# Experts' gate by the hyperbolic tangent, four sines in one step, eight accumulating transfers, gated tiles in halves

## The chip, the cores and the metric

One core of one Trainium2 chip runs the kernel. The metric is the device time of one execution in microseconds; lower is better.

## The reference, cut to what matters

Two layers of attention and feed-forward on 2 x 1024 tokens of width 256. The diff acts on the first layer's experts, on the kernel of the state-space convolution that is computed beside them, and on the centring of the experts' weights.

```python
# first layer's feed-forward: 8 experts, top 2 of them for each token
comb = (one_hot(topk_idx, E) * topk_val[..., None]).sum(axis=-2)
for e in range(E):
    h = einsum('btd,hd->bth', x, W1[e]) + b1[e]
    a, b = split(h, 2, axis=-1)
    g = a * sigmoid(b)
    eo = einsum('bth,dh->btd', g, Wo) + bo
    out = out + eo * comb[..., e:e + 1]
...
# second layer: kernel of the convolution
powers = exp(dtA[:, :, None] * arange(L))          # dtA is complex
K = 2.0 * einsum('dn,dnl->dl', dC, powers).real
```

## The kernel before

Five engines run in streams of their own, held together by semaphores. The first attention works in 32 units of 128 tokens by 8 heads; beside it GpSimd issues 16 accumulating transfers that add minus the last row of each expert's weights to its other rows. Then the 4096 chosen (token, expert) rows, sorted by expert, pass in 39 tiles: GpSimd gathers a tile, TensorE turns and multiplies it, ScalarE takes the sigmoid, VectorE multiplies, GpSimd scatters the result. Among these tiles, in a rhythm of eight, the convolution's kernel is made in four chunks: angles on VectorE, sines and exponentials on ScalarE, the exponentials' input on GpSimd, products on TensorE. After that the gated tiles come back from memory in four blocks of four tiles, VectorE weighs and adds the two of each token, TensorE turns the sum and projects it down, and the second attention begins with the scores of its first tile.

Of the kernel before, what the change touches and what calls it, by code (L numbers as in the profile page):

```python
# [88 lines left out]
def build(nc, d, out, last="F"):  # L89
    ctx = ExitStack()  # L90
    with ctx:
# [224 lines left out]
        def load(eng, dst, src, signal):  # L316
            eng.dma_start(dst, src).then_inc(s[signal], 16)
# [50 lines left out]
        def _(sp):  # L368
# [43 lines left out]

            sp.wait_ge(s["own_a"], 2)
            sp.dma_start(scr_w.rearrange("o (r n) -> (o r) n", n=D), lastw[:]).then_inc(s["wB_in"], 16)
            sp.wait_ge(s["w1_centred"], 16 * KD * NE)
            load(sp, w1all[P - 1:P, KD - 1, :, :].rearrange("p e n -> p (e n)"), d["b1e"].rearrange("e n -> (e n)").rearrange("(o n) -> o n", o=1),
                 "w1all_in")
            sp.wait_ge(s["b1r_ready"], 3)
# [23 lines left out]
            if "C" in stages:  # L442

                sp.wait_ge(s["k_sb"], 2 * KCH)
                for j in range(4):
                    sp.dma_start(scr_k.rearrange("(a b) n -> a b n", b=R)[:, :, j * NS:(j + 1) * NS],
                                 KT[32 * j:32 * j + 32, :, :]).then_inc(s["k_out"], 16)
                sp.wait_ge(s["xbA"], NT)
                for i in range(2):
                    sp.wait_ge(s[f"gs{i}"], 16 * ((ST + 1 - i) // 2))  # L450

                def load_gated(i):
                    for k in range(NSEL):
                        rowsb = scr_g[(k * NT + 4 * i) * P:(k * NT + 4 * i + 4) * P, :]
                        load(sp, yg[i][:, k, :, :], rowsb.rearrange("(t p) n -> p t n", p=P), f"gy{i % 2}")

                for tiles, signal in ((slice(0, 1), "gy_first"), (slice(1, 2), "gy1"), (slice(2, 4), "gy0")):
                    for k in range(NSEL):
                        rowsb = scr_g[k * NT * P:(k * NT + 4) * P, :].rearrange("(t p) n -> p t n", p=P)
                        load(sp, yg[0][:, k, tiles, :], rowsb[:, tiles, :], signal)  # L460

                sp.wait_ge(s["prepC_v"], 4)
                sp.wait_ge(s["gy1"], 32)
                load_gated(1)

                sp.wait_ge(s["gy0"], 32)
                load_gated(2)

                sp.wait_ge(s["gy1"], 64)
                sp.wait_ge(s["sum_ready"], 4)  # L470
                load_gated(3)
                sp.wait_ge(s["k_out"], 64)
                load(sp, KL, scr_k.rearrange("(k p) n -> p k n", p=P), "k_in")
                load(sp, DF, d["c_dftf"].rearrange("(k p) n -> p k n", p=P), "k_in")

                load(sp, FX, d["c_dftx"].rearrange("p (a b) -> p a b", b=P), "dfx_in")

                sp.wait_ge(s["ks_ps"], 8)
                load(sp, w1, chunked("L1_xattn_W1", KD), "w2_in")
                load(sp, w2, chunked("L1_xattn_W2", HID1 // P), "w2_in")  # L480
# [17 lines left out]
        def _(pe):  # L498
# [305 lines left out]
            if "C" in stages:  # L804
# [27 lines left out]
                for T in range(NT + 1):  # L832
                    if T < NT:
                        pe.wait_ge(s["sum_ready"], T + 1)
                        if T >= 2:
                            pe.wait_ge(s["sumT_sb"], T - 1)
                        for f in range(4):
                            ins = pe.transpose(ps[:, 4 + T % 2, f * P:(f + 1) * P], G[:, T % 2, f * P:(f + 1) * P], ident[:])  # L838
                        ins.then_inc(s["sumT_ps"], 1)
                    if T:  # L840
                        n = T - 1
                        pe.wait_ge(s["sumT_sb"], n + 1)
                        if n >= 2:
                            pe.wait_ge(s["xB_done"], n - 1)
                        for f in range(4):
                            ins = mm(ps[:, 6 + n % 2, 0:D], GT[:, n % 2, f, :], wof[:, f, :], f == 0, f == 3)
                        ins.then_inc(s["oB_ps"], 1)
                    if T == NT - 3:
                        turn_u(0)
                        turn_u(1)  # L850
                    elif T == NT - 1:
                        scores(0)

                def b1_folded(first, end):
# [281 lines left out]
        def _(a):  # L1136
# [83 lines left out]
            for S in range(NU + LAG):  # L1220
# [8 lines left out]
                if S < NU:  # L1229
# [13 lines left out]
                            put_z(1, 1, 7)  # L1243
                    if S == 3:
                        put_q(1, 0, 7)
                    if S == 8:
                        a.wait_ge(s["wB_in"], 16 * WB_IN)
                        own.done(a.activation(lastw[:], lastw[:], ACT.Copy, scale=-1.0))
                    if (S - LATE) % 8 == 2 and j:
# [26 lines left out]
            if "B" in stages:  # L1276
# [40 lines left out]
                for st in range(max(ST, KOFF + KCH * KPARTS + 2)):  # L1317
                    if st < ST:
                        u = st
                        a.wait_ge(s["h_ps"], u + 1)  # L1320
                        if u >= 2:
                            a.wait_ge(s["g_ready"], u - 1)
                        a.activation(sig[:, u % 2, :], bank(2 * (u % 2) + 1), ACT.Sigmoid).then_inc(s["sig_ready"], 1)  # L1323
                        if u + 2 < ST:
                            put_x(u + 2)
                    c, part = (st - KOFF) // KPARTS, (st - KOFF) % KPARTS
                    if 1 <= c <= KCH and part < 2:

                        a.wait_ge(s["k_ps"], 2 * (c - 1) + part + 1)
                        rowsk = slice(64 * part, 64 * part + 64)  # L1330
                        copy(KT[rowsk, :, (c - 1) * 16:c * 16].rearrange("p b c -> p c b"),
                             ps[rowsk, 7, :].rearrange("p (c b) -> p c b", b=R)).then_inc(s["k_sb"], 1)
                    if 0 <= c < KCH and part in (1, 2):

                        i = part - 1
                        a.wait_ge(s["k_trig"], 2 * c + 1 + i)
                        own.done(a.activation(tk[2 * i], tk[2 * i], ACT.Sin, scale=two_pi))
                        a.activation(tk[2 * i + 1], tk[2 * i + 1], ACT.Sin, scale=-two_pi, bias=halfpi[:])\
                            .then_inc(s["k_sin"], 1)
                    if 0 <= c < KCH and part == 3:  # L1340
                        a.wait_ge(s["kv_arg"], 2 * c + 2)
                        for mag in (Pr, Qr):
                            a.activation(mag, mag, ACT.Exp).then_inc(s["mag_ready"], 1)
            if "C" in stages:
# [25 lines left out]
                for T in range(NT):  # L1370
                    if T == NT - 2:
                        put_uT(0)
                        put_uT(1)
                    a.wait_ge(s["sumT_ps"], T + 1)
                    if T >= 2:
                        a.wait_ge(s["oB_ps"], T - 1)
                    copy(GT[:, T % 2, :, :].rearrange("p f c -> p (f c)"), bank(4 + T % 2)).then_inc(s["sumT_sb"], 1)
                    if T >= TB + 4:
                        norm_u(0, 2 * (T - TB - 4))
                        norm_u(0, 2 * (T - TB - 4) + 1)  # L1380
# [8 lines left out]
                        a.wait_ge(s["maskC"], 3)  # L1389
                    copy(AT[0:S2, T * P:(T + 1) * P], ps[0:S2, 4, 0:P]).then_inc(s["AT_sb"], 1)  # L1390

                put_scores(0)
                for n in range(NT + 1):
                    if n < NT:
                        a.wait_ge(s["sC_read"], n + 1)
# [142 lines left out]
        def _(p):  # L1538
# [47 lines left out]
            for S in range(NU + 1):  # L1586
# [17 lines left out]
                    rstd_A(2 + u // 9)  # L1604
                if u in (16, 24) and "B" in stages:
                    rstd_B(u // 8 - 2)
                if 12 <= u < 12 + KD * NE:
                    e, k = (u - 12) // KD, (u - 12) % KD
                    if u == 12:
                        p.wait_ge(s["w1all_in"], 16 * NE)  # L1610
                        p.wait_ge(s["wB_in"], 16 * (WB_IN + 1))
                    p.dma_start(w1all[:, k, e, :], scr_w[:, e * 2 * HID0:(e + 1) * 2 * HID0].broadcast_to([P, 2 * HID0]),
                                accum_op=ALU.add).then_inc(s["w1_centred"], 16)
            if "B" in stages:
                rstd_B(2)
                for pair in range(2):
# [201 lines left out]
        def _(v):  # L1818
# [216 lines left out]
            if "B" in stages:  # L2035
# [102 lines left out]
                tt(cw[:, NSEL, :], cw[:, 0, :], cw[:, 1, :], ALU.add)  # L2138
                own.settle()
                v.nop().then_inc(s["cw_ready"], 1)  # L2140
                v.wait_ge(s["z_out"], 16 * NBLK)

                def turns4(o, r):
# [13 lines left out]
                for st in range(max(ST, KOFF + KCH * KPARTS)):  # L2157
                    if st < ST:
                        u = st
                        v.wait_ge(s["sig_ready"], u + 1)  # L2160
                        if u >= 2:
                            v.wait_ge(s[f"gs{u % 2}"], 16 * (u // 2))
                        v.tensor_tensor(gt[:, u % 2, :], bank(2 * (u % 2)), sig[:, u % 2, :], ALU.mult).then_inc(s["g_ready"], 1)  # L2163

                    if st == ST - 3 and "C" in stages:

# [57 lines left out]
            if "C" in stages:  # L2224
# [5 lines left out]
                def sum_gated(T):  # L2230

                    i, t = T // 4, T % 4
                    if i:
                        v.wait_ge(s[f"gy{i % 2}"], 32 * (i // 2 + 1 + i % 2))
                    else:
                        v.wait_ge(s[("gy_first", "gy1", "gy0", "gy0")[t]], 32)
                    if T >= 2:
                        v.wait_ge(s["sumT_ps"], T - 1)
                    ts(G[:, T % 2, :], yg[i][:, 0, t, :], cw[:, 0, T:T + 1], None, ALU.mult)
# [517 lines left out]
```

## Time and profile before

| what | before |
|---|---|
| time, median of 3 runs | 748.7 us (748.17 to 749.81) |
| profiled execution | 747.8 us, its span 746.0 us |
| TensorE busy | 646.2 us, 87% of the span |
| VectorE busy | 536.0 us, 72% |
| GpSimd busy | 392.2 us, 53% |
| ScalarE busy | 324.3 us, 43% |
| chain that ended last | TensorE 49%, VectorE 21%, GpSimd 11%, ScalarE 6%, DMA 5% |

The chain is followed back from the last instruction, at each step to what released it. The shares are averages over stages, so what a step of the change is worth has to be read in its own stage.

### The profile page before, as it was taken

Reading aid. Unit: us, or ns where it says so; the run is one execution under the profiler, and the core shown is the slowest. Engines: PE = TensorE matmul, PEld = TensorE weight load, DVE = VectorE, ACT = ScalarE, POOL = GpSimd, SP = SyncE. Lnnn points to the kernel's source line nnn. Section 1 sums busy time; section 2 is a strip of 40 time slices with the busy share of each in tenths; the row PEclk is TensorE's granted clock in tenths of the full one; section 3 lists DMA queues with packets and bytes.
Section 4 is the critical chain, followed back from the end, with each engine's and each line's share of the span. In section 5 each row is a group of like instructions: output and inputs, shape, how many; then the busy total and the mean of one; then the engine's idle time right before and its main releaser. Section 6 shows DMA issues by size and latency. Waiting matters only on the chain.

```text
span 746.0 us, 10911 instructions
## 1 busy us (share of the span) xinstructions
PE 646.2 (87%) x3370; PEld 369.1 (49%) x3370; DVE 536.0 (72%) x1662; ACT 324.3 (43%) x747; POOL 392.2 (53%) x488
## 2 busy tenths in 40 slices
PE   5788898879899788888779689978997999989995
PEld 4434455644345353534357444434543564747584
DVE  5778776484994774835458799999976795763675
ACT  2655665233827456482213658877012211031221
POOL 3868999125988787876303288887300120211232
PEclk9999999669989999999989889999699999999998
DMA  7962787212122222222597000210100000000011
GB/s 207 322 237 45 149 150 143 99 58 71 63 85 86 70 81 70 86 79 86 148 351 292 0 2 0 77 38 1 57 0 1 0 2 0 0 1 1 0 50 63
DMA packets 35316, 61.04 MB, mean 82 GB/s; under 512 B 8982, under 2 KB 21785, under 8 KB 35003
## 3 DMA queue, kind: packets, MB, share of 16 engines
q1 hardware_dynamic: 27676, 36.36, 14.7%
q0 software_dynamic: 7296, 23.73, 12.3%
q8 instruction: 28, 0.46, 0.3%
q10 hardware_dynamic: 288, 0.26, 0.1%
q14 instruction: 28, 0.23, 0.1%
HBM read 44.84 MB, written 15.50 MB: 81 GB/s over the span
## 4 chain that ended last, share of the span: by engine, by line
PE 49%; DVE 21%; POOL 11%; ACT 6%; issue 6%; DMA 5%; SPq 1%; POOLq 0%; DVEq 0%; ACTq 0%
PE ps L500 45%; DVE arena L2332 5%; DVE arena L2316 3%; DVE arena L1822 2%; DMA arena<-scr_z,idsU 2%; POOL arena L1599 2%; DMA arena<-scr_g 2%; POOL scr_g L1646 1%; PE ps L559 1%; ACT L1323 1%; ACT arena L1140 1%; DVE arena L2101 1%; POOL kp L1593 1%; POOL arena L1637 1%; PE ps L838 1%
## 5 line engine op out<-in xcount | busy, mean ns | idle before, releaser
L500 PE MATMUL ps<-arena 64*32 64x32 f32 (+9 forms) x2346 | 476.0, 394 | 31.2 <-DVE arena L2163 11.2
L500 PEld LDWEIGHTS ps<-arena 64*32 64x32 f32 (+6 forms) x2346 | 226.8, 151 | 221.5 <-issue 191.0
L1140 ACT ACTIVATE arena<-ps 128x512 f32<-128x512 f32 (+7 forms) x286 | 121.4, 455 | 199.2 <-PE ps L500 85.3
L346 POOL TENSOR_SCALAR rstd<-mv 128x1 f32<-128x1 f32 (+2 forms) x32 | 12.7, 397 | 188.1 <-DVE mv L340 178.1
L2163 DVE TENSOR_TENSOR arena<-ps,arena 128x512 f32<-128x512 f32 x39 | 26.9, 690 | 68.2 <-ACT arena L1323 66.2
L1646 POOL DMA_INDIRECT scr_g<-arena,destU x39 | 49.7, 1273 | 34.0 <-DVE arena L2163 26.1
L1637 POOL DMA_INDIRECT arena<-scr_z,idsU x39 | 48.7, 1250 | 19.1 <-PE ps L764 6.9
L1323 ACT ACTIVATE arena<-ps 128x512 f32<-128x512 f32 x39 | 23.4, 599 | 75.3 <-PE ps L500 75.2
L1490 ACT ACTIVATE arena<-ps,b1p 128x512 f32<-128x512 f32 x32 | 22.0, 687 | 74.5 <-PE ps L500 74.5
L2332 DVE MATCH_REPLACE8 arena<-arena 128x77 f32<-128x77 f32 x256 | 54.2, 223 | 0.0
L1599 POOL TENSOR_TENSOR arena<-arena 128x616 f32<-128x616 f32 x32 | 45.4, 1420 | 0.0
L2316 DVE MAX8 arena<-arena 128x8 f32<-128x77 f32 x256 | 41.8, 226 | 4.6 <-ACT arena L1367 4.6
L1822 DVE TENSOR_TENSOR arena<-arena 128x1024 f32<-128x1024 f32 (+8 forms) x42 | 39.6, 943 | 0.8
L1822 DVE TENSOR_TENSOR arena<-arena,kp 128x1024 f32<-128x1024 f32 (+1 forms) x36 | 39.4, 1114 | 0.6
L559 PE MATMUL ps<-ident,arena 128*128 128x128 f32 (+1 forms) x160 | 24.9, 288 | 13.2 <-POOL arena L1599 11.2
L1919 DVE TENSOR_REDUCE arena<-ps 128x8 f32<-128x616 f32 x32 | 25.1, 785 | 10.5 <-PE ps L500 10.0
L500 PE MATMUL ps<-wof,arena 128*128 128x256 f32 x128 | 31.4, 390 | 0.0
L559 PEld LDWEIGHTS ps<-ident,arena 128*128 128x128 f32 (+1 forms) x160 | 17.0, 141 | 27.2 <-POOL arena L1599 18.4
L1231 ACT ACTIVATE arena<-arena 128x616 f32<-128x616 f32 x32 | 22.9, 716 | 13.7 <-DVE arena L1923 13.7
L348 POOL TENSOR_TENSOR rstd<-rstd,neghalf 128x1 f32<-128x1 f32 (+2 forms) x32 | 25.9, 810 | 2.7
L1923 DVE TENSOR_TENSOR arena<-ps,arena 128x616 f32<-128x616 f32 x32 | 25.6, 799 | 1.1
L500 PEld LDWEIGHTS ps<-wof,arena 128*128 128x128 f32 x128 | 24.1, 198 | 2.9
(232 smaller groups left out, 997.1 us busy)
## 6 DMA issues: line engine op xcount, KB each, us to landing
arena<-in_w1t SPq DMA_DIRECT2D x8, 1024.0 KB
arena<-scr_w POOLq DMA_DIRECT2D x16, 512.0 KB, 5.4
arena<-scr_g SPq DMA_DIRECT2D x6, 1024.0 KB, 10.3
scr_z<-arena SPq DMA_DIRECT2D x4, 512.0 KB, 3.1
arena<-in_c_dftf SPq DMA_DIRECT2D x1, 2048.0 KB, 16.8
arena<-in_L_xattn_W SPq DMA_DIRECT2D x2, 1024.0 KB, 6.3
out<-X SPq DMA_DIRECT2D x14, 128.0 KB, 1.7
X<-in_x SPq DMA_DIRECT2D x2, 512.0 KB, 4.8
```

The costliest lines, as they stand in the source:

```text
L348: p.tensor_tensor(rstd[:, at:at + n], rstd[:, at:at + n], neghalf[:, 0:n], ALU.pow).then_inc(s[signal], 1)
L500: return pe.matmul(o, l, r, start=first, stop=final)
L559: ins = pe.transpose(o, Pb[:, u % PBUF, c * P:c * P + m], ident[:])
L1140: return a.activation(o, i, ACT.Copy)
L1323: a.activation(sig[:, u % 2, :], bank(2 * (u % 2) + 1), ACT.Sigmoid).then_inc(s["sig_ready"], 1)
L1599: p.tensor_tensor(pv, pv, smA[:, u % PBUF, :].unsqueeze(2).broadcast_to([P, HG, S2]), ALU.mult)\
L1637: p.indirect_dma_start(xg[:, st % 2, :], None, scr_z, bass.IndirectOffsetOnAxis(ap=idsU[:, st:st + 1], axis=0))\
L1646: p.indirect_dma_start(scr_g, bass.IndirectOffsetOnAxis(ap=destU[:, u:u + 1], axis=0), gt[:, u % 2, :], None).then_inc(s[f"gs{u % 2}"], 16)
L1822: own.done(v.tensor_tensor(o, x, y, op))
L2163: v.tensor_tensor(gt[:, u % 2, :], bank(2 * (u % 2)), sig[:, u % 2, :], ALU.mult).then_inc(s["g_ready"], 1)
L2316: own.done(v.max(top[:, par, h, 8 * r:8 * r + 8], hv(cur)[:, h, :]))
L2332: ins = v.match_replace(hv(Rr)[:, h, :], top[:, par, h, 8 * r:8 * r + 8], hv(cur)[:, h, :], TAKEN)
```

## The change

The gate is computed as a * (tanh(b/2) + 1), and the missing factor 1/2 goes into the weights of the two experts. All four sines of a chunk stand in its step 3, and its two exponentials in step 2. The accumulating transfers cover two experts each, from unit 9 on instead of 12. The second block of gated tiles is fetched in two halves, the first of them after the first tile of block 0 has landed. The first tile's scores are computed and copied out one tile earlier.

```diff
@@ sync
-            sp.wait_ge(s["w1_centred"], 16 * KD * NE)
+            sp.wait_ge(s["w1_centred"], 16 * KD * NE // 2)
...
-                def load_gated(i):
+                def load_gated(i, first, end, signal):
                     for k in range(NSEL):
-                        rowsb = scr_g[(k * NT + 4 * i) * P:(k * NT + 4 * i + 4) * P, :]
-                        load(sp, yg[i][:, k, :, :], rowsb.rearrange("(t p) n -> p t n", p=P), f"gy{i % 2}")
+                        rowsb = scr_g[(k * NT + 4 * i + first) * P:(k * NT + 4 * i + end) * P, :]
+                        load(sp, yg[i][:, k, first:end, :], rowsb.rearrange("(t p) n -> p t n", p=P), signal)
...
                 sp.wait_ge(s["prepC_v"], 4)
+                sp.wait_ge(s["gy_first"], 32)
+                load_gated(1, 0, 2, "gy_first")
                 sp.wait_ge(s["gy1"], 32)
-                load_gated(1)
+                load_gated(1, 2, 4, "gy1")
                 sp.wait_ge(s["gy0"], 32)
-                load_gated(2)
+                load_gated(2, 0, 4, "gy0")
@@ tensor
-                    elif T == NT - 1:
+                    elif T == NT - 2:
                         scores(0)
@@ scalar
-                    if S == 8:
+                    if S == 6:
                         a.wait_ge(s["wB_in"], 16 * WB_IN)
                         own.done(a.activation(lastw[:], lastw[:], ACT.Copy, scale=-1.0))
...
-                        a.activation(sig[:, u % 2, :], bank(2 * (u % 2) + 1), ACT.Sigmoid).then_inc(s["sig_ready"], 1)
+                        a.activation(sig[:, u % 2, :], bank(2 * (u % 2) + 1), ACT.Tanh, scale=0.5).then_inc(s["sig_ready"], 1)
...
-                    if 0 <= c < KCH and part in (1, 2):
-
-                        i = part - 1
-                        a.wait_ge(s["k_trig"], 2 * c + 1 + i)
-                        own.done(a.activation(tk[2 * i], tk[2 * i], ACT.Sin, scale=two_pi))
-                        a.activation(tk[2 * i + 1], tk[2 * i + 1], ACT.Sin, scale=-two_pi, bias=halfpi[:])\
-                            .then_inc(s["k_sin"], 1)
                     if 0 <= c < KCH and part == 3:
+
+                        for i in range(2):
+                            a.wait_ge(s["k_trig"], 2 * c + 1 + i)
+                            own.done(a.activation(tk[2 * i], tk[2 * i], ACT.Sin, scale=two_pi))
+                            a.activation(tk[2 * i + 1], tk[2 * i + 1], ACT.Sin, scale=-two_pi, bias=halfpi[:])\
+                                .then_inc(s["k_sin"], 1)
+                    if 0 <= c < KCH and part == 2:
                         a.wait_ge(s["kv_arg"], 2 * c + 2)
                         for mag in (Pr, Qr):
                             a.activation(mag, mag, ACT.Exp).then_inc(s["mag_ready"], 1)
...
+                    elif T == NT - 1:
+                        put_scores(0)
                     a.wait_ge(s["sumT_ps"], T + 1)
...
-                put_scores(0)
                 for n in range(NT + 1):
@@ gpsimd
-                if 12 <= u < 12 + KD * NE:
-                    e, k = (u - 12) // KD, (u - 12) % KD
-                    if u == 12:
+                if 9 <= u < 9 + KD * NE // 2:
+                    k, e = (u - 9) % KD, (u - 9) // KD * 2
+                    if u == 9:
...
-                    p.dma_start(w1all[:, k, e, :], scr_w[:, e * 2 * HID0:(e + 1) * 2 * HID0].broadcast_to([P, 2 * HID0]),
-                                accum_op=ALU.add).then_inc(s["w1_centred"], 16)
+                    p.dma_start(w1all[:, k, e:e + 2, :].rearrange("p e n -> p (e n)"),
+                                scr_w[:, e * 2 * HID0:(e + 2) * 2 * HID0].broadcast_to([P, 4 * HID0]), accum_op=ALU.add).then_inc(s["w1_centred"], 16)
@@ vector
+                ts(cw[:, 0:NSEL, :], cw[:, 0:NSEL, :], 0.5, None, ALU.mult)
...
-                        v.tensor_tensor(gt[:, u % 2, :], bank(2 * (u % 2)), sig[:, u % 2, :], ALU.mult).then_inc(s["g_ready"], 1)
+                        stt(gt[:, u % 2, :], sig[:, u % 2, :], 1.0, bank(2 * (u % 2)), ALU.add, ALU.mult).then_inc(s["g_ready"], 1)
...
-                    if i:
-                        v.wait_ge(s[f"gy{i % 2}"], 32 * (i // 2 + 1 + i % 2))
+                    if i == 0:
+                        v.wait_ge(s[("gy_first", "gy1", "gy0", "gy0")[t]], 32)
+                    elif i == 1:
+                        v.wait_ge(s[("gy_first", "gy1")[t // 2]], 64)
                     else:
-                        v.wait_ge(s[("gy_first", "gy1", "gy0", "gy0")[t]], 32)
+                        v.wait_ge(s[("gy0", "gy1")[i - 2]], 64 + 32 * (i - 2))
```

## Rows read from the trace of the kernel before

**Rows 1.** Timeline, ScalarE and GpSimd: start, us, engine, line, operation, count, [idle before].

```profile
150.27 0.31 ACT L1281 ACTIVATE kp<-kp 128x128 f32<-128x128 f32 x1 [2.88 <-PEq L331]
...
234.31 3.93 POOL L1668 TENSOR_TENSOR arena<-kp,ramps 128x1024 f32<-128x1024 f32 x2
...
243.32 1.28 ACT L1343 ACT_TABLE_LOAD   x1
...
247.93 0.60 ACT L1323 ACTIVATE arena<-ps 128x512 f32<-128x512 f32 x1
...
249.53 1.72 POOL L1646 DMA_INDIRECT scr_g<-arena,destU  x1 [3.27 <-DVE arena L2163]
```

**Rows 2.** Timeline of VectorE, the combining stage and the start of the second attention.

```profile
386.45 0.49 DVE L1825 TENSOR_SCALAR arena<-arena,cw 128x512 f32<-128x512 f32 x1 [2.45 <-DMA arena<-scr_g]
...
417.80 0.38 DVE L2316 MAX8 arena<-arena 128x8 f32<-128x77 f32 x2 [3.21 <-ACT arena L1367]
```

**Rows 3.** Chain of waits, first stage: start, us, what.

```profile
112.74 1.19 POOL arena L1612
```

More of the change, by code:

```diff
@@ L450, in _ @@
                     sp.wait_ge(s[f"gs{i}"], 16 * ((ST + 1 - i) // 2))
-                def load_gated(i):
+                def load_gated(i, first, end, signal):
                     for k in range(NSEL):
-                        rowsb = scr_g[(k * NT + 4 * i) * P:(k * NT + 4 * i + 4) * P, :]
-                        load(sp, yg[i][:, k, :, :], rowsb.rearrange("(t p) n -> p t n", p=P), f"gy{i % 2}")
[L457 to L460, printed above, removed]
+                        rowsb = scr_g[(k * NT + 4 * i + first) * P:(k * NT + 4 * i + end) * P, :]
+                        load(sp, yg[i][:, k, first:end, :], rowsb.rearrange("(t p) n -> p t n", p=P), signal)
+                load_gated(0, 0, 1, "gy_first")
+                load_gated(0, 1, 2, "gy1")
+                load_gated(0, 2, 4, "gy0")
                 sp.wait_ge(s["prepC_v"], 4)
+                sp.wait_ge(s["gy_first"], 32)
+                load_gated(1, 0, 2, "gy_first")
                 sp.wait_ge(s["gy1"], 32)
-                load_gated(1)
+                load_gated(1, 2, 4, "gy1")
                 sp.wait_ge(s["gy0"], 32)
-                load_gated(2)
+                load_gated(2, 0, 4, "gy0")
                 sp.wait_ge(s["gy1"], 64)
                 sp.wait_ge(s["sum_ready"], 4)
-                load_gated(3)
+                load_gated(3, 0, 4, "gy1")
                 sp.wait_ge(s["k_out"], 64)
```

## The prediction

> Three places of the kernel are touched, and each has its own limit.
>
> In the experts' stage the eight-tile rhythm of the kernel parameters counts. Before, a chunk costs ScalarE six table loads of 1.28 us: around both pairs of sines, before the exponentials and after them. The hyperbolic tangent at 150.27 ran behind an exponential with no load ahead of it, so it shares that table, and two loads remain: about 20 us of ScalarE work go over four chunks. I expect nearly none of it on the path. The exponentials move one tile earlier, but their input comes from GpSimd, whose multiplies start at 234.31 and take 3.93 us, to 238.24; GpSimd is issuing without a gap there. From 238.24 the new order needs 2.0 us of exponentials, about 1.1 of gate and copies, 1.28 of load, 4.2 of four sines and 1.28 of load, so the next gate starts near 248.1, against 247.93 before [rows 1]. The first chunk starts its ring later by some 2.5 us, which GpSimd hands on through its scatters. I put the stage at +2 us.
>
> In the combining stage the fifth gated tile is waited for 2.45 us; its half block is now issued earlier and lands in time: -2.4. The first scores reach VectorE behind the last down projection, after 3.21 us of idle; one tile earlier frees about 2.1: -2.1 [rows 2].
>
> In the first stage an accumulating issue of GpSimd stands on the chain once or twice in each eight units, 0.6 to 1.2 us each [rows 3]. Eight issues instead of sixteen, from unit 9 to 16, clear most of it: -2.
>
> Sum: +2 - 2.4 - 2.1 - 2.0 = -4.5, so 744.2 us. The strongest way to slower: every chunk, not only the first, hands on its 2.5 us, +10 against -6.5, which gives 752. The other side is GpSimd catching up, with up to 3 us a chunk regained and a time near 738.
>
> Predicted 744.2 us, range 738.5 to 749.0; faster by over 0.2% 0.72, within 0.2% 0.15, slower by over 0.2% 0.13.

## The result, and the profile after

The changed kernel took 747.52 us (median of 20 runs, 745.44 to 750.54) against 750.09 us of the kernel before (20 runs, 746.8 to 755.87). The ratio is 0.9955 with a 95% interval of 0.9933 to 0.9976: faster by 3.4 us of 750, between 1.8 and 5.0. The ratio is formed from all runs of both kernels, not from the two medians: these lie 2.6 us apart, the means (750.9 and 747.5 us) 3.4.

The profiled execution of the changed kernel took 747.68 us with a span of 745.8 us, only 0.2 us below the span before; the profiled execution before, of 747.8 us, was one of the faster ones of its kernel. The two profiles are therefore read stage by stage, not by their ends. From the page of the changed kernel, busy time by engine and the chain that ended last:

```profile
PE 646.4 (87%) x3370; PEld 369.7 (50%) x3370; DVE 536.5 (72%) x1663; ACT 299.9 (40%) x729; POOL 385.3 (52%) x480
...
PE 52%; DVE 23%; POOL 10%; ACT 6%; issue 5%; DMA 2%; SPq 1%; POOLq 0%; DVEq 0%; ACTq 0%
```

ScalarE is busy 24.4 us less, of which 16 table loads of 1.283 us are 20.5. The transfers' share of the chain fell from 5% to 2%. Neither tells how much the end moved; for that five marks cut the span: GpSimd's copy for unit 10 of the first attention (A), its first step behind the last unit (B), the first and the last gate on ScalarE (C, D), VectorE's first search for maxima (E).

| us | A to B | B to C | C to D, experts | D to E, combining | E to end |
|---|---|---|---|---|---|
| before | 74.95 | 48.41 | 187.72 | 52.38 | 328.2 |
| changed | 73.03 | 50.63 | 190.06 | 48.18 | 329.3 |

The 1.1 us of the last column are not put down to the change: the profiles of the six other kernels below show 329.0 to 329.8 us there as well, and only the one of the kernel before shows 328.2. The experts' stage became longer although ScalarE does less in it. Timeline of ScalarE in the changed kernel, second chunk; it answers to the table load and the gate of [rows 1] (L1324 is the gate, L1344 the exponentials, L1338 and L1339 the sines):

```profile
238.44 0.60 ACT L1324 ACTIVATE arena<-ps 128x512 f32<-128x512 f32 x1 [3.25 <-PE ps L501]
238.93 0.44 ACT L1141 ACTIVATE arena<-ps 128x128 f32<-128x128 f32 x2
241.42 2.00 ACT L1344 ACTIVATE arena<-arena 128x1024 f32<-128x1024 f32 x2 [2.05 <-POOL arena L1670]
243.33 0.58 ACT L1324 ACTIVATE arena<-ps 128x512 f32<-128x512 f32 x1
243.81 0.43 ACT L1141 ACTIVATE arena<-ps 128x128 f32<-128x128 f32 x2
244.26 1.28 ACT L1338 ACT_TABLE_LOAD   x1
245.55 1.06 ACT L1338 ACTIVATE arena<-arena 128x1024 f32<-128x1024 f32 x1
246.51 1.13 ACT L1339 ACTIVATE arena<-arena,halfpi 128x1024 f32<-128x1024 f32 x1
247.55 1.04 ACT L1338 ACTIVATE arena<-arena 128x1024 f32<-128x1024 f32 x1
248.50 1.13 ACT L1339 ACTIVATE arena<-arena,halfpi 128x1024 f32<-128x1024 f32 x1
249.65 1.28 ACT L1324 ACT_TABLE_LOAD   x1
250.95 0.60 ACT L1324 ACTIVATE arena<-ps 128x512 f32<-128x512 f32 x1
```

The exponentials wait 2.05 us for GpSimd's multiplies. Behind them stand, in one row, a gate, a load, four sines and a load, and the next gate comes 9.53 us after the exponentials began. The waits of ScalarE in the whole stage (total us, times, longest), in the changed kernel:

```profile
engine line waited for: us in total, times, longest us
...
ACT arena L1344 <- POOL arena L1670: 13.3, 4, 6.5
```

This wait did not exist before. Against the 20.5 us of loads saved, 13.3 us of waiting for GpSimd were added.

VectorE in the combining stage and at the start of the second attention, changed kernel, answering to [rows 2]:

```profile
384.92 0.47 DVE L1827 TENSOR_SCALAR arena<-arena,cw 128x512 f32<-128x512 f32 x1
...
387.09 0.47 DVE L1827 TENSOR_SCALAR arena<-arena,cw 128x512 f32<-128x512 f32 x1
...
416.49 0.66 DVE L2321 MAX8 arena<-arena 128x8 f32<-128x77 f32 x4 [1.04 <-ACT arena L1368]
```

The fifth tile at 387.09 follows the fourth without a wait for a transfer, and the first search for maxima finds its scores after 1.04 us of idle instead of 3.21.

In the first attention the issue that [rows 3] shows on the chain at 112.74 is gone: of the accumulating issues four pieces, 3.15 us together, stood on the chain before, and one of 0.60 us stands there now. GpSimd comes from mark A to mark B in 1.9 us less. Between B and C 2.2 us are lost again. TensorE in three stretches there, changed kernel (us, busy, granted clock, DMA share, GB/s):

```profile
core 0: us, PE busy (x), PEclk, DMA share, GB/s
...
130.00:150.00 20.00, 17.43 (x90) 0.67 0.15 52
150.00:162.00 12.00, 9.00 (x38) 0.64 0.27 91
162.00:175.00 13.00, 9.52 (x45) 0.74 0.07 20
```

and the kernel before:

```profile
core 0: us, PE busy (x), PEclk, DMA share, GB/s
...
130.00:150.00 20.00, 17.20 (x91) 0.70 0.30 102
150.00:162.00 12.00, 9.02 (x34) 0.51 0.29 91
162.00:175.00 13.00, 8.81 (x54) 1.00 0.11 30
```

In the last stretch, where the routing table's last products and the first turns of the experts run, the granted clock is 1.00 (2.4 GHz) before and 0.74 after, which is part of the stretch at 1.2 GHz.

### The profile page after: what moved, and what is told of

It reads as the page before. It is cut to its first block, busy times and chain, and to the rows that moved or that the text cites. A ratio compares the mean times of both kernels' runs of the same rounds, so it can differ in the third digit from the quotient of the medians.

```text
span 745.8 us, 10888 instructions
## 1 busy us (share of the span) xinstructions
PE 646.4 (87%) x3370; PEld 369.7 (50%) x3370; DVE 536.5 (72%) x1663; ACT 299.9 (40%) x729; POOL 385.3 (52%) x480
## 4 chain that ended last, share of the span: by engine, by line
PE 52%; DVE 23%; POOL 10%; ACT 6%; issue 5%; DMA 2%; SPq 1%; POOLq 0%; DVEq 0%; ACTq 0%
PE ps L501 48%; DVE arena L2337 5%; DVE arena L1824 3%; DVE arena L2321 3%; POOL arena L1601 2%; DVE arena L1830 1%; PE ps L560 1%; ACT arena L1339 1%; POOL scr_g L1648 1%; ACT arena L1141 1%; PE ps L839 1%; DVE arena L2103 1%; POOL kp L1595 1%; DMA wo<-in_wo 1%; ACT arena L1324 1%
## 5 line engine op out<-in xcount | busy, mean ns | idle before, releaser
L1830 DVE SCALAR_TENSOR_TENSOR arena<-arena,ps 128x512 f32<-128x512 f32 x39 | 26.8, 686 | 71.1 <-ACT arena L1324 66.6
L1324 ACT ACTIVATE arena<-ps 128x512 f32<-128x512 f32 x39 | 23.3, 597 | 86.8 <-PE ps L501 86.8
L1601 POOL TENSOR_TENSOR arena<-arena 128x616 f32<-128x616 f32 x32 | 41.4, 1293 | 0.0
## 6 DMA issues: line engine op xcount, KB each, us to landing
arena<-scr_w POOLq DMA_DIRECT2D x8, 1024.0 KB, 15.6
```

What stands on the lines that cost most here:

```text
L1324: a.activation(sig[:, u % 2, :], bank(2 * (u % 2) + 1), ACT.Tanh, scale=0.5).then_inc(s["sig_ready"], 1)
L1601: p.tensor_tensor(pv, pv, smA[:, u % PBUF, :].unsqueeze(2).broadcast_to([P, HG, S2]), ALU.mult)\
L1830: return v.scalar_tensor_tensor(out=o, in0=x, scalar=c, in1=y, op0=op0, op1=op1)
```

## The experiments

Each kernel was timed beside the kernel before on its chip. The edits are given in short, not line by line.

### The gate and the order of sines and exponentials, alone

```diff
-  ACT.Sigmoid ... ALU.mult            # sines in steps 1 and 2, exponentials in step 3
+  ACT.Tanh, scale=0.5 ... stt(ALU.add, ALU.mult); cw * 0.5
+  exponentials in step 2, four sines in step 3
```

> The kernel before with the experts' gate and the order of sines and exponentials alone changed. Theory (the exponentials, one tile earlier, wait for GpSimd's multiplies, so the ring through GpSimd sets a chunk's length and the saved table loads buy nothing): the first gate behind the first chunk's sines is about 3.5 us late, each later chunk is as long as before (41.1 us), and the kernel is slower by 2 to 3 us, ratio 1.003 to 1.004. Rival (ScalarE's loads were on the path, and the gain of the whole change comes from here): 5 us less for each of four chunks at most, at least 3 us in all, ratio 0.996 or below.

Measured: 751.97 us against 748.47, ratio 1.0048 (1.0021 to 1.0076). From first to last gate 190.13 us against 187.72. Its ScalarE waits in the stage:

```profile
ACT arena L1343 <- POOL arena L1668: 13.1, 4, 6.5
```

This part of the change makes the kernel slower, and the wait for GpSimd's multiplies comes with it. The rival falls. The first gate behind the first chunk's sines comes 31.59 us after the first gate of all instead of 28.04, as expected; the ratio lies a little above the expected 1.003 to 1.004, which its interval covers.

### The halves and the earlier scores, alone

```diff
+  load_gated(1, 0, 2, "gy_first") behind tile 0, load_gated(1, 2, 4, "gy1") behind tile 1
-  scores(0) at T == NT - 1, put_scores(0) behind the loop
+  scores(0) at T == NT - 2, put_scores(0) at T == NT - 1
```

> The kernel before with the halves of the second gated block and the earlier first scores alone. Theory (these two carry the measured gain): the fifth gated tile is summed about 2.3 us earlier, the first search for maxima begins about 2.1 us earlier still, together 4.4 us at the start of the second attention and 3.5 to 4.4 us at the end, ratio 0.994 to 0.9955. Rival (what starts earlier is taken back by later waits): under 1 us, ratio 0.999 or above.

Measured: 745.1 us against 748.47, ratio 0.9948 (0.9926 to 0.997). The experts' stage is 187.70 us, as before; from the last gate to the first search for maxima 47.75 us instead of 52.38. VectorE's timeline:

```profile
381.10 0.47 DVE L1827 TENSOR_SCALAR arena<-arena,cw 128x512 f32<-128x512 f32 x1
...
383.27 0.47 DVE L1827 TENSOR_SCALAR arena<-arena,cw 128x512 f32<-128x512 f32 x1
...
412.64 0.66 DVE L2320 MAX8 arena<-arena 128x8 f32<-128x77 f32 x4 [1.04 <-ACT arena L1368]
```

The theory holds: of the 4.6 us in this stage 3.9 (2.2 to 5.5) are left at the end by the ratio, so the rival, a gain of under 1 us, falls.

### The accumulating transfers, alone

```diff
-  if 12 <= u < 28: one expert each, 16 transfers of 512 KB
+  if 9 <= u < 17: two experts each, 8 transfers of 1024 KB; lastw negated at S == 6
```

> The kernel before with eight accumulating transfers from unit 9 in place of sixteen from unit 12, alone. Theory: GpSimd's issues leave the chain only in the last sixteen units, and the first attention ends 0.4 to 1.2 us earlier; ratio 0.998 to 0.9995. Rival (GpSimd sets the pace of this attention): 3 us or more, ratio 0.996 or below.

Measured: 747.88 us against 748.47, ratio 0.9987 (0.9966 to 1.0007): no difference that the runs resolve. Mark A to B takes 73.50 us instead of 74.95, somewhat more of a gain than expected, and B to C 50.66 instead of 48.41. TensorE in the last stretch ahead of the experts:

```profile
162.00:175.00 13.00, 10.98 (x52) 0.70 0.07 21
```

The 1.4 us that the attention gains are given back between B and C, where the granted clock of this stretch is 0.70 instead of 1.00. The rival, that GpSimd sets the pace, falls.

### The changed kernel with its two steps exchanged

```diff
-  if part == 3: four sines             +  if part == 2: four sines
-  if part == 2: two exponentials       +  if part == 3: two exponentials
```

> The changed kernel with two steps exchanged: the four sines in step 2, the two exponentials in step 3; table loads stay at two in a chunk. Theory (only the wait of the exponentials for GpSimd's multiplies spoils the new order): the idle of 2.0 to 2.4 us ahead of the exponentials is gone, the gate behind them comes about 1.8 us sooner than before in each chunk, the experts' stage is 7 us shorter than before and 10 us shorter than with the change, ratio to the kernel before about 0.982 to 0.986. Rival (the block of four sines with two loads, nearly 7 us with no gate in it, is what holds the tiles up, wherever it stands): the stage is as long as with the change, ratio 0.995 to 0.997.

Measured: 741.05 us against 748.47, ratio 0.9899 (0.987 to 0.9927). From first to last gate 183.58 us, against 190.06 in the changed kernel and 187.72 before. ScalarE's timeline, second chunk, from the load behind the four sines on:

```profile
240.53 1.28 ACT L1324 ACT_TABLE_LOAD   x1
241.83 0.60 ACT L1324 ACTIVATE arena<-ps 128x512 f32<-128x512 f32 x1
242.32 0.44 ACT L1141 ACTIVATE arena<-ps 128x128 f32<-128x128 f32 x2
242.64 2.01 ACT L1344 ACTIVATE arena<-arena 128x1024 f32<-128x1024 f32 x2
244.53 0.61 ACT L1324 ACTIVATE arena<-ps 128x512 f32<-128x512 f32 x1
```

No idle stands ahead of the exponentials, and none of ScalarE's waits in the stage is for GpSimd:

```profile
ACT arena L1324 <- PE ps L501: 93.4, 31, 4.8
ACT arena L1141 <- PE ps L501: 15.1, 8, 2.6
ACT arena L1141 <- PE ps L765: 0.6, 1, 0.6
```

The same instructions with the same eight loads, two steps exchanged, take 6.5 us off the stage. So it was the place of the exponentials, and not the block of sines, that cost the time. The size was expected at 10 us and came out at 6.5, and the ratio lies outside the expected 0.982 to 0.986. Where the rest went was not isolated. In the second chunk, GpSimd's waits for VectorE were 1.2 us in the 42 us from 204 on, so GpSimd itself may be the next limit there.

### The earlier scores, alone

```diff
-  scores(0) at T == NT - 1, put_scores(0) behind the loop
+  scores(0) at T == NT - 2, put_scores(0) at T == NT - 1
```

> The kernel before with the first tile's scores one tile earlier, alone. Theory (of the combining stage's gain the earlier scores are the part that every execution gets, while the halves save a wait for the fifth tile that was 2.45 us, 1.42 us and none in three executions without them): VectorE's idle time ahead of the first search for maxima falls from 3.21 to 1.04 us, the kernel is 2 us faster, ratio 0.997 to 0.998. Rival (the halves carry the gain): no difference that can be measured, ratio 0.999 to 1.001.

Measured: 747.3 us against 748.94, ratio 0.9967 (0.993 to 1.0003). The size is about what the theory has, but the interval reaches 1, so the times alone do not exclude the rival. VectorE's timeline:

```profile
391.36 0.48 DVE L1826 TENSOR_SCALAR arena<-arena,cw 128x512 f32<-128x512 f32 x1 [1.17 <-DMA arena<-scr_g]
...
420.55 0.66 DVE L2317 MAX8 arena<-arena 128x8 f32<-128x77 f32 x4 [1.04 <-ACT arena L1367]
```

The idle time ahead of the maxima is 1.04 us, and the fifth tile again waits for its block, 1.17 us here.

### The whole change with the gate and its order put back

```diff
-  Tanh, exponentials in step 2, four sines in step 3
+  Sigmoid, sines in steps 1 and 2, exponentials in step 3
```

> The whole change with the experts' gate and the order of sines and exponentials put back: sigmoid, sines in steps 1 and 2, exponentials in step 3; transfers, halves and scores stay changed. Theory (the new order costs some 2.3 us of the experts' stage and the rest of the change brings all of the gain): ratio to the kernel before 0.990 to 0.994, the experts' stage from first to last gate 187.7 us as before. Rival (the table loads saved are part of the gain): slower than the whole change, ratio 0.997 or above.

Measured: 744.93 us against 748.94, ratio 0.994 (0.9909 to 0.9971). The experts' stage takes 187.89 us, as before the change; from the last gate to the maxima 49.13 us. The ratio lies on the edge of what was expected, and below that of the whole change (0.9955), but the two intervals overlap. That the gate's part costs time is shown by its own run and by the length of the stage, not by this difference.

The three parts multiply to 0.9948 x 1.0048 x 0.9987 = 0.9983, with the whole at 0.9955. With intervals of 0.2 to 0.3% on each part this is no contradiction, but it leaves about 2 us unassigned.

## Why the prediction was right about the gain, and which step failed

Forecast were 744.2 us, 4.5 us less than before, as a sum of four terms: experts' stage +2, the fifth gated tile -2.4, the first scores -2.1, the first attention -2. Measured were 747.52 us against 750.09, a ratio of 0.9955, 3.4 us less. **The gain comes from the combining stage**: with the halves of the second gated block and the earlier first scores alone the kernel took 745.1 us against 748.47, ratio 0.9948 (0.9926 to 0.997), 3.9 us, and from the experts' last gate to the first search for maxima of the second attention 47.75 us passed instead of 52.38.

Experts' stage, said to lose about 2 us although 16 table loads go: it held. From first to last gate the stage went from 187.72 to 190.06 us, and the gate with its new order alone made the kernel slower, ratio 1.0048 (1.0021 to 1.0076). The prediction put the reason in the order: the exponentials, one tile earlier, would wait for GpSimd's multiplies, and the row of sines and loads behind them would end no sooner than before. In the trace of the changed kernel the exponentials wait 13.3 us in four chunks, and not at all for GpSimd before. The gate behind the first chunk's sines comes 31.59 us after the first gate of all instead of 28.04. The next two such gates then follow at 41.11 and 41.07 us, against 42.19 and 41.17. So the first chunk loses 3.5 us, sized at 2.5 in the prediction, the second regains 1.1, and 2.3 us are left at the last gate; the loss does not grow with every chunk, which was the prediction's way to a slower kernel. The prediction's way to a faster one, 738 us with up to 3 us regained in each chunk, does not add up (four times 3 us off 744.2 are about 732), and no chunk regained that much. Exchanging sines and exponentials in the changed kernel removed the wait and shortened the stage by 6.5 us, to 183.58 and a kernel of 741.05 us against 748.47: of the 20 us of loads that the prediction held to be nearly off the path, some 4 us are worth having in the other order.

What a table load costs was read from the trace: 1.28 us. The section "What ACT_TABLE_LOAD costs" of the page "ScalarE: Activation LUTs" of the Trainium skill gives about 1283 ns for the load, and the trace agrees. The same section of the Trainium skill adds about 1380 ns of drain for each switch, and here the trace differs: before the change a copy ends at 232.00, the load runs from 232.01, and the sine starts at 233.31, so that the measured price of a switch is 1.3 us. That page of the Trainium skill, in its section "Table sets: the hidden batching unit", lists the hyperbolic tangent in the set of the exponential, and the changed trace agrees: two loads in a chunk, both at the sines.

First scores, said to bring 2.1 us: held in the trace. VectorE's idle ahead of the first search for maxima fell from 3.21 to 1.04 us, in every execution that has this edit; with it alone the ratio was 0.9967 (0.993 to 1.0003).

Fifth gated tile, said to bring 2.4 us: the mechanism held, the size belonged to one execution. Where the block still came whole, the tile waited 2.45 us in the kernel before, 1.42 with the transfers changed alone, 1.17 with the scores changed alone, and not at all with the gate changed alone. With the halves VectorE never waited for it, so the term is worth between nothing and 2.4 us.

First attention, said to bring 2 us: this is the step that failed. "Eight issues instead of sixteen ... clear most of it: -2" was right up to the end of the attention, where GpSimd came 1.9 us sooner, and wrong about the end of the kernel. The stretch from there to the experts' first gate grew from 48.41 to 50.63 us, while TensorE's granted clock in 162 to 175 us was 0.74 instead of 1.00. With the transfers changed alone the ratio was 0.9987 (0.9966 to 1.0007), no difference that can be told from none. All four kernels with the new transfers show 50.5 to 50.7 us in this stretch; of the four without, three show 48.3 to 48.4 and one, whose attention had run 5 us longer, 50.5. The loss goes with TensorE's granted clock: in the first 12 us behind the end of the attention it is 0.57 in all five profiles with the longer stretch and 0.72 in all three with the shorter one, and from 35 to 48 us behind it 0.74 against 1.00. TensorE was busy for 9.96 us of those first 12 in all eight. As one kernel with the old transfers is among the five, the new transfers are not needed for the loss; what sets the clock there, and whether the transfers cause it in the other four, is not shown.

The sum came out close because the lost 2 us of the first attention and the fifth tile's uncertain share are small beside the range; it is not proof of each term. There is luck in it, too: the ratios of the three parts, each measured alone, multiply to 0.9983, about 1.3 us, so some 2 us of the measured 3.4 are assigned to no part, which the intervals of 0.2 to 0.3% on each ratio allow.

## What to carry to other kernels

When the loads or switches of an engine are saved by reordering, look at who makes the inputs of the moved operation: moving the exponentials ahead of the sines, one tile earlier, brought 13.3 us of waiting for GpSimd against 20.5 us of saved loads and made the stage 2.3 us longer, while the same saving in the other order made it 4.1 us shorter than before. Price a wait for a transfer from several executions, since it is the difference of two arrivals and one trace shows only one draw. A gain of 2 us far ahead of the end is not yet a gain of the kernel; follow it to the next stage's first instruction.

## What the runs showed of the hardware

The length of the first attention changed by 5 us between executions of the same instructions, with TensorE's granted clock. In the kernel with only the scores changed, which is the kernel before up to the combining stage, it took 80.13 us from GpSimd's copy for unit 10 to its first step behind the last unit, instead of 74.95. TensorE in two stretches of it, in that kernel (us, busy, granted clock, of which 1.00 is 2.4 GHz and 0.50 is 1.2 GHz, DMA share, GB/s):

```profile
60.00:65.00 5.00, 4.82 (x15) 0.51 0.00 0
...
115.00:125.00 10.00, 8.49 (x36) 0.66 0.93 164
```

In the kernel before the granted clock was 0.77 and 1.00 in the same stretches. Ahead of the first, from 55 to 60 us, TensorE had been busy 1.56 of 5 us there, and 2.87 of 5 in the kernel before.

An accumulating transfer of twice the bytes cost GpSimd no more to issue: a median of 1.04 us for the eight of 1024 KB in the changed kernel (0.87 to 1.86) against 1.16 for the sixteen of 512 KB before (0.85 to 2.14), while its median time from issue to landing went from 5.4 to 15.6 us. Nothing waited for that landing on the chain.
